# A gated recurrence over eight heads: one instruction for all heads instead of two woven halves

### Which function is being tuned?

```python
def rec_step(carry, inp):                       # H = 8 heads, DH = 32
    R, h = carry
    zt, kt, vt, bt = inp
    q_rec = softmax(h, axis=-1)
    v_old = einsum('bhij,bhj->bhi', R, kt)
    R = R + (bt * (vt - v_old))[..., :, None] * kt[..., None, :]
    h = zt + einsum('bhij,bhj->bhi', R, q_rec)
    return (R, h), h
R0, h0 = 0, 0
_, hs = lax.scan(rec_step, (R0, h0), (z, rk, rv, rbeta))   # 8 steps
```

### Which lines change?

All eight heads go through one recurrence: each VectorE instruction, each ScalarE exponential, each copy out of PSUM and each matmul covers eight heads (256 values of a row) instead of four (128). The two PSUM banks, before one for each half, are now used in turn by even and odd steps, so that the first sum of a step waits only for the copy of the step before last. The instructions woven in from other work keep their places.

```diff
-H_EXPS = 2 * (ROWS - 1)
+H_EXPS = ROWS - 1
...
-            def rec(t, half):
+            def rec(t):
...
-                hh = slice(half * HH, (half + 1) * HH)
-                p_, qd_, qr_, eh_, hmax_ = prod[:, hh], qd[:, hh], qr[:, hh], eh[:, hh], hmax[:, hh]
-                w_ = wprod[:, hh]
-                h_sum = h_ps[half][:, 0:HH * DH].rearrange("p (h d) -> p h d", h=HH)
+                p_, qd_, eh_, hmax_, w_ = prod, qd, eh[:], hmax[:], wprod
...
-                    wait(dve, z_summed[half], t * ROWS + i)
-                    a.did(V.tensor_tensor(zprod[:, hh, 0:m, :],
-                                          dots[:, hh, 0:m, 2 * i + 1].unsqueeze(3).broadcast_to([P, HH, m, DH]),
-                                          u[:, hh, 0:m, :], ALU.mult))
+                    wait(dve, z_summed, t * ROWS + i)
+                    a.did(V.tensor_tensor(zprod[:, :, 0:m, :],
+                                          dots[:, :, 0:m, 2 * i + 1].unsqueeze(3).broadcast_to([P, H, m, DH]),
+                                          u[:, :, 0:m, :], ALU.mult))
...
-                        dve.wait_ge(h_exp, t * H_EXPS + (2 * (i - 1) + half + 1))
-                        a.did(V.tensor_tensor(p_[:, :, 0:m + 1, :], rk[:, hh, 0:m + 1, :],
-                                              eh_.unsqueeze(2).broadcast_to([P, HH, m + 1, DH]), ALU.mult))
+                        dve.wait_ge(h_exp, t * H_EXPS + ((i - 1) + 1))
+                        a.did(V.tensor_tensor(p_[:, :, 0:m + 1, :], rk[:, :, 0:m + 1, :],
+                                              eh_.unsqueeze(2).broadcast_to([P, H, m + 1, DH]), ALU.mult))
...
-                        dve.wait_ge(h_summed[half], t * ROWS + (i + 1))
+                        h_sum = h_ps[i % 2][:, 0:HD].rearrange("p (h d) -> p h d", h=H)
+                        dve.wait_ge(h_summed, t * ROWS + (i + 1))
                         a.did(V.tensor_reduce(hmax_, h_sum, AX, ALU.max))
...
-                halves = rec(t, 0), rec(t, 1)
...
-                for k, _ in enumerate(halves[0]):
-                    next(halves[1], None)
+                for k, _ in enumerate(rec(t)):
...
-                def summed(half, src, m, last):
-                    for j in range(m):
-                        mm = T_.matmul(h_ps[half][:, 0:HH * DH], ident[:], src[:, half * HH:(half + 1) * HH, j, :],
-                                       start=(j == 0 and not last), stop=(j == m - 1 and last), skip_group_check=True)
+                def summed(i, src, last):
+                    for j in range(i + 1):
+                        mm = T_.matmul(h_ps[i % 2][:, 0:HD], ident[:], src[:, :, j, :],
+                                       start=(j == 0 and not last), stop=(j == i and last), skip_group_check=True)
                     return mm
...
-                    for half in range(2):
-
-                        pe.wait_ge(v_did[f"rec{half}"], t * STEPS[f"rec{half}"] + REC_Z(i))
-                        wait(pe, hs_copied[half], t * ROWS + i)
-                        summed(half, zprod, i + 1, False).then_inc(z_summed[half], 1)
-                    for half in range(2):
-                        pe.wait_ge(v_did[f"rec{half}"], t * STEPS[f"rec{half}"] + REC_P2(i))
-                        summed(half, prod, i + 1, True).then_inc(h_summed[half], 1)
+
+                    pe.wait_ge(v_did["rec"], t * STEPS["rec"] + REC_Z(i))
+                    wait(pe, hs_copied, t * ROWS + (i - 1))
+                    summed(i, zprod, False).then_inc(z_summed, 1)
+                    pe.wait_ge(v_did["rec"], t * STEPS["rec"] + REC_P2(i))
+                    summed(i, prod, True).then_inc(h_summed, 1)
...
-                            part = eh[:, half * HH:(half + 1) * HH]
-                            S.activation(part, part, ACT.Exp).then_inc(h_exp, 1)
+                        act.wait_ge(v_did["rec"], t * STEPS["rec"] + REC_EXP(i))
+                        S.activation(eh[:], eh[:], ACT.Exp).then_inc(h_exp, 1)
...
-                        S.copy(hs[:, i, half * HH:(half + 1) * HH],
-                               h_ps[half][:, 0:HH * DH].rearrange("p (h d) -> p h d", h=HH)).then_inc(hs_copied[half], 1)
+                    S.copy(hs[:, i], h_ps[i % 2][:, 0:HD].rearrange("p (h d) -> p h d", h=H)).then_inc(hs_copied, 1)
```

More of the change, by code:

```diff
@@ L24 @@
 H, DH = 8, 32
-HH = H // 2
-H_EXPS = 2 * (ROWS - 1)
+H_EXPS = ROWS - 1
 HD = H * DH
@@ L91 @@
 STEPS = dict(setup=20 + RSQRT + ROWS + 8, encode=9 + RSQRT, front=NORM + 6 + RSQRT, mix=8, dots=17, rkprep=2, rksum=4, rdots=15,
-             back=NORM + 2, gates=19, init=2, delta=14, rdelta=13, rec0=74, rec1=74, tail=NORM + 5)
+             back=NORM + 2, gates=19, init=2, delta=14, rdelta=13, rec=74, tail=NORM + 5)
 def is_first(t):
@@ L328, in build @@
         y_copied = sem("y_copied")
-        z_summed = [sem(f"z_summed{i}") for i in range(2)]
-        h_summed = [sem(f"h_summed{i}") for i in range(2)]
-        hs_copied = [sem(f"hs_copied{i}") for i in range(2)]
+        z_summed = sem("z_summed")
+        h_summed = sem("h_summed")
+        hs_copied = sem("hs_copied")
         out_stored = sem("out_stored")
@@ L346, in done @@
         def done(eng, stage, tiles):
-            for name in ("rec0", "rec1") if stage == "rec" else (stage,):
-                wait(eng, v_did[name], tiles * STEPS[name])
+            wait(eng, v_did[stage], tiles * STEPS[stage])
         @block.sync
@@ L645, in dot @@
                 a = stage("dots", t)
-                for half in range(2):
-                    wait(dve, h_summed[half], t * ROWS)
+                wait(dve, h_summed, t * ROWS)
                 for i in range(ROWS):
@@ L755, in r_delta @@
                 a.close()
-            def rec(t, half):
-                a = stage(f"rec{half}", t)
-                hh = slice(half * HH, (half + 1) * HH)
-                p_, qd_, qr_, eh_, hmax_ = prod[:, hh], qd[:, hh], qr[:, hh], eh[:, hh], hmax[:, hh]
-                w_ = wprod[:, hh]
-                h_sum = h_ps[half][:, 0:HH * DH].rearrange("p (h d) -> p h d", h=HH)
+            def rec(t):
+                a = stage("rec", t)
+                p_, qd_, eh_, hmax_, w_ = prod, qd, eh[:], hmax[:], wprod
                 def z_products(i):
                     m = i + 1
-                    wait(dve, z_summed[half], t * ROWS + i)
-                    a.did(V.tensor_tensor(zprod[:, hh, 0:m, :],
-                                          dots[:, hh, 0:m, 2 * i + 1].unsqueeze(3).broadcast_to([P, HH, m, DH]),
-                                          u[:, hh, 0:m, :], ALU.mult))
+                    wait(dve, z_summed, t * ROWS + i)
+                    a.did(V.tensor_tensor(zprod[:, :, 0:m, :],
+                                          dots[:, :, 0:m, 2 * i + 1].unsqueeze(3).broadcast_to([P, H, m, DH]),
+                                          u[:, :, 0:m, :], ALU.mult))
                     assert a.n == REC_Z(i)
@@ L779, in rec @@
                     if i == 0:
-                        a.did(V.tensor_reduce(qd_[:, :, 1:2], rk[:, hh, 1:2, :], AX, ALU.add))
+                        a.did(V.tensor_reduce(qd_[:, :, 1:2], rk[:, :, 1:2, :], AX, ALU.add))
                         yield
@@ L796, in rec @@
                         a.settle()
-                        a.did(V.tensor_tensor(w_[:, :, 0:m, 0:m], rdots[:, hh, 0:m, 0:m],
-                                              qd_[:, :, 1:m + 1].unsqueeze(2).broadcast_to([P, HH, m, m]), ALU.mult))
-                        a.did(V.reciprocal(qr_, qd_[:, :, 0]))
+                        a.did(V.tensor_tensor(w_[:, :, 0:m, 0:m], rdots[:, :, 0:m, 0:m],
+                                              qd_[:, :, 1:m + 1].unsqueeze(2).broadcast_to([P, H, m, m]), ALU.mult))
+                        a.did(V.reciprocal(qr[:], qd_[:, :, 0]))
                         yield
@@ L805, in rec @@
                         a.did(V.tensor_tensor(qd_[:, :, 1:m + 1], qd_[:, :, 1:m + 1],
-                                              qr_.unsqueeze(2).broadcast_to([P, HH, m]), ALU.mult))
+                                              qr[:].unsqueeze(2).broadcast_to([P, H, m]), ALU.mult))
                         yield
                         a.settle()
-                    a.did(V.tensor_tensor(p_[:, :, 0:m, :], ru[:, hh, 0:m, :],
-                                          qd_[:, :, 1:m + 1].unsqueeze(3).broadcast_to([P, HH, m, DH]), ALU.mult))
+                    a.did(V.tensor_tensor(p_[:, :, 0:m, :], ru[:, :, 0:m, :],
+                                          qd_[:, :, 1:m + 1].unsqueeze(3).broadcast_to([P, H, m, DH]), ALU.mult))
                     assert a.n == REC_P2(i)
@@ L820, in rec @@
                         a.settle()
-                        a.did(V.tensor_tensor(eh_, h_sum, hmax_.unsqueeze(2).broadcast_to([P, HH, DH]), ALU.subtract))
+                        a.did(V.tensor_tensor(eh_, h_sum, hmax_.unsqueeze(2).broadcast_to([P, H, DH]), ALU.subtract))
                         assert a.n == REC_EXP(i)
@@ L943, in iteration @@
```

(19 more changed lines are left out.)

### What does the profiler show before the change?

How to read it: one execution, slowest core, us unless ns; L and a number is a source line. 1 busy time by engine, 2 the same in 40 slices (tenths; PEclk the granted TensorE clock), 3 DMA queues, 4 the chain that set the end, 5 groups by cost and what they waited for, 6 DMA issues and landing times.

```text
span 3217.3 us, 32910 instructions
## 1 busy us (share of the span) xinstructions
PE 1937.4 (60%) x9586; PEld 1210.0 (38%) x9586; DVE 2833.0 (88%) x5343; ACT 768.4 (24%) x1648; POOL 480.4 (15%) x261
## 2 busy tenths in 40 slices
PE   2771856565674756566484656657485656658475
PEld 1440624335251523325161433525162332516161
DVE  1569899998989899998989999899999999899982
ACT  0340222222222222222222222222222222222212
POOL 0000030110303030030303012030303002030302
PEclk9875777787786877687787778779677768778687
DMA  2000020100202010110202011020201011020202
GB/s 64 0 0 0 1 53 1 35 22 6 52 4 53 0 44 13 24 33 4 53 4 53 0 31 26 4 53 4 53 0 48 9 24 33 3 53 3 53 4 57
DMA packets 66130, 78.59 MB, mean 24 GB/s; under 512 B 28639, under 2 KB 33024, under 8 KB 65794
## 3 DMA queue, kind: packets, MB, share of 16 engines
q1 hardware_dynamic: 66018, 77.51, 9.7%
HBM read 72.25 MB, written 5.24 MB: 24 GB/s over the span
## 4 chain that ended last, share of the span: by engine, by line
DVE 45%; issue 27%; PE 19%; ACT 5%; SPq 2%; DVEq 1%; DMA 0%; POOL 0%; ACTq 0%; POOLq 0%
PE h_ps L1126 10%; DVE dots L656 3%; DVE rdots L713 3%; PE ring_ps L1043 3%; DVE prod L790 3%; DVE qd L794 2%; DVE zprod L770 2%; DVE prod L809 2%; DVE ksum L625 2%; SPq L357 2%; DVE prod L652 2%; DVE hs L709 2%; DVE u L667 1%; ACT ex L1283 1%; DVE rk L680 1%
## 5 line engine op out<-in xcount | busy, mean ns | idle before, releaser
L440 POOL TENSOR_TENSOR gx<-xT,gb 128x512 f32<-128x512 f32 x256 | 479.7, 1886 | 2717.1 <-DMA gb<-g_rows 2273.9
L1126 PE MATMUL h_ps<-zprod,ident 128*128 128x128 f32 x2304 | 393.1, 343 | 343.4 <-DVE zprod L770 319.4
L1126 PEld LDWEIGHTS h_ps<-zprod,ident 128*128 128x128 f32 x2304 | 370.1, 253 | 430.6 <-issue 394.3
L1157 PE MATMUL l_pair<-gx,w 64*128 64x512 f32 x1024 | 344.9, 726 | 203.3 <-POOL gx L440 161.2
L1043 PE MATMUL ring_ps<-slowT,oT 64*128 64x256 f32 (+2 forms) x1024 | 329.8, 539 | 121.2 <-ACT kq L1284 109.0
L1334 ACT ACTIVATE hT<-l_pair 128x1024 f32<-128x1024 f32 x256 | 263.7, 1030 | 484.8 <-PE l_pair L1157 484.8
L1126 PE MATMUL h_ps<-prod,ident 128*128 128x128 f32 x2304 | 305.8, 290 | 104.5 <-DVE prod L809 104.5
L1126 PEld LDWEIGHTS h_ps<-prod,ident 128*128 128x128 f32 x2304 | 284.9, 202 | 120.1 <-DVE prod L809 119.8
L1366 ACT ACTIVATE eh<-eh 128x128 f32<-128x128 f32 x224 | 69.6, 311 | 1063.7 <-DVE eh L821 1063.7
L1170 PE MATMUL y_ps<-hT,w 128*64 128x512 f32 x1024 | 306.7, 680 | 0.1
L1043 PEld LDWEIGHTS ring_ps<-slowT,oT 64*128 64x128 f32 x1024 | 160.2, 217 | 233.9 <-ACT kq L1284 173.3
(11 more groups left out here) (185 smaller groups left out, 2769.8 us busy)
## 6 DMA issues: line engine op xcount, KB each, us to landing
gb<-g_rows SPq DMA_DIRECT2D x256, 256.0 KB, 4.0
out_h<-h_all SPq DMA_DIRECT2D x16, 256.0 KB, 2.9
prod<-in_dft SPq DMA_DIRECT2D x1, 1536.0 KB
w<-in_L_ffn_w SPq DMA_DIRECT2D x3, 512.0 KB
g_rows<-gT SPq DMA_DIRECT2D x16, 64.0 KB, 1.5
ex<-in_phase SPq DMA_DIRECT2D x1, 873.0 KB
u<-in_L_attn_slow_W SPq DMA_DIRECT2D x2, 324.0 KB
b2rows<-in_L_ffn_b SPq DMA_DIRECT2D x8, 4.0 KB, 2.0
```

The source lines that it names most:

```text
L440: pool.tensor_tensor(gx[e % 2][:], xT[:], gb[slot][:, e % CHUNK, :], ALU.mult).then_inc(gx_ready, 1)
L1126: mm = T_.matmul(h_ps[half][:, 0:HH * DH], ident[:], src[:, half * HH:(half + 1) * HH, j, :], start=(j == 0 and not last), stop=(j == m - ...
L1157: mm = T_.matmul(l1_ps[a], w1[rows, e, :], gx[e % 2][rows, :], start=True, stop=True)
```

### How fast was the old version?

| | |
|---|---|
| median of 3 runs | 3202.9 us (3200.78 to 3218.14) |
| profiled execution, own time | 3219.14 us |
| profiled execution, span | 3217.3 us |
| VectorE busy | 2833.0 us (88%), 5343 instructions |
| TensorE busy | 1937.4 us (60%), 9586 instructions |
| ScalarE busy | 768.4 us (24%), 1648 instructions |
| GpSimd busy | 480.4 us (15%) |
| mean granted TensorE clock | 0.768 |
| chain that ended last | VectorE 45%, issue 27%, TensorE 19%, ScalarE 5% |

### Faster or slower?

| | before | after |
|---|---|---|
| median of the runs taken together | 3207.95 us (3200.78 to 3218.14) | 3265.36 us (3264.02 to 3270.03) |
| profiled execution, span | 3217.3 us | 3262.1 us |
| VectorE busy, instructions | 2833.0 us, 5343 | 2797.7 us, 4159 |
| TensorE busy, instructions | 1937.4 us, 9586 | 1955.8 us, 7282 |

The account below looks back on a forecast made before the run. VectorE was taken to set the pace, waiting in later steps for TensorE's sums. VectorE's 0.5, shorter waits' 2.5 and the tile's end's 1 us made 4 us a tile, 64 us in all: 3140 us, range 3090 to 3190.

Parts of the forecast that it names:

- TensorE's sums: TensorE in the recurrence: merged sums remove 2.5 us of VectorE's waiting and 1 us at the tile's end, per tile.
- VectorE sets the pace: Recurrence: VectorE is busy for most of it and waits 86 us for TensorE's sums, 5.4 us a tile.
- A merged VectorE instruction saves 0.06 us: VectorE in the recurrence: one instruction instead of two saves about 0.06 us; 74 fewer a tile give 4.5 us.
- what goes back: VectorE's saving, per tile: 3 us lost to the longer exponential passage, perhaps another 1 us to settling; 0.5 us remains.
- settling: Between dependent VectorE instructions with no other work woven in: costs perhaps another 1 us a tile.
- The passage through the exponential gets longer: Row maximum to next product: 1.4 us merged against 1.13, losing 0.4 us in each of seven steps, 3 us a tile.
- A pass of 256 columns takes 0.17 us: TensorE's sums: 0.17 us replaces 0.23 for two 128-column passes; at eight rows the last sum falls from 3.7 to 2.7.
- The waits for the sums shrink by 2.5 us a tile: VectorE in the recurrence: shorter TensorE sums remove about 2.5 of the 5.4 us of waiting a tile.
- the tile's end: Where the last sum holds back the next tile's projections: the shorter sum saves 1 us a tile.
- The strongest way to a slower kernel: TensorE's shorter sums get the half clock, waits grow 1.5 us a tile, exponential chain bare: about 3225 us; slower 0.07.

### Why was the prediction wrong?

The forecast was 3140 us (3090 to 3190), with 0.84 for a faster kernel; measured were 3265 us against 3208, slower by 1.8%. The main cause: the two halves had covered each other's latencies in a chain that goes from VectorE to TensorE, back to VectorE, to ScalarE and back again. With one stream every hand-over is bare. VectorE waited 23.5 us more for the z sum, 18.1 us more for the second sum and 35.2 us more for the exponential, against 35.3 us of work saved.

The step of the forecast that failed most is TensorE's sums. Merging them was to give 3.5 us a tile, 56 us. With only the sums merged, and so with one signal for both halves, the kernel took 3274 us beside 3214: 60 us slower.

Part of the loss came by TensorE's clock. Since VectorE's product came later, TensorE stood idle longer in front of the second sum over four rows (1.87 instead of 1.20 us in the tile shown), and the mean granted clock in it was 0.57 instead of 1.00, most of it at the level of 1.2 GHz: 3.42 us for 1.99 us of work. The sum was slow like this in 14 of 16 tiles, where it had been in 1. This part is the larger one: the changed kernel with nothing but useless matmuls in TensorE's idle time took 3237 us, 28 us less than without them and 22 us more than the kernel before beside it (3215), so 28 to 35 of the 57 us hang on this clock. The other 22 us are what the bare hand-overs cost beyond the work saved.

These 22 us can be split with three kernels in which that sum was slow in only one or two tiles. Beside the kernel before, the one with the sums merged and extra matmuls was 28 us slower; the one with VectorE merged too, but the passage through the exponential in halves, 12 us; the one with everything merged and extra matmuls, 22 us. So the sums cost 28 us, VectorE's merging gave back 16, and the passage cost 10, each uncertain by about 10 us.

Point by point:

- *VectorE sets the pace and waits 86 us for TensorE's sums.* Right, and the reason why the forecast should have asked first when each signal comes, and only then how long each instruction lasts.
- *A merged VectorE instruction saves 0.06 us, 72 us in all, 8 us net after what goes back.* The size was off. Busy time fell by 35.3 us, 0.03 us for each of 1184 instructions (2833.0 - 2797.7, over 5343 - 4159). The 0.06 us hold where independent work follows: a product of 2048 elements took 2.29 us in the changed kernel too. But before, 2115 of the recurrence's 2368 instructions began while the one ahead was still in work, for the twin stood between an instruction and what depends on it; after, 687 of 1184 did. The overlap came to 171 us before and 39 after. With the sums merged in both, the kernel with VectorE merged as well (exponential apart) took 3226 us and the one with VectorE in halves 3274. Of these 48 us the merging itself is worth about 16, as above; the rest came with the clock. The 1 us a tile that the forecast set aside for settling had no row behind it and was not measured by itself; what the runs show in its place is this lost overlap.
- *The passage through the exponential gets longer, 1.4 us in all, which costs 3 us a tile (0.3 us in each of seven steps beside what merging saves there).* The length was right: 1.37 us from the maximum to the product (1629.78 to 1631.15), and 0.41 us of waiting in it. The wait rose by 35.2 us, 2.2 us a tile. With this passage alone back in halves the kernel took 3226 us, ratio 1.0042, and the exponential's wait was 7.6 us. But that took the clock along, for TensorE's idle time got shorter too: the sum over four rows was slow in only 2 tiles. Against the 3237 us of the changed kernel with extra matmuls, slow in 1, the passage's own price is about 10 us, where 0.3 us in seven steps of 16 tiles come to 34. That step was too dear.
- *A pass of 256 columns takes 0.17 us where two of 128 take 0.23.* Wrong, and the step that carried most of the gain. Sixteen passes of 256 columns took 3.62 us at the full clock, 0.226 us each; thirty-two of 128 took 3.74 us, 0.117 each. The sum over eight rows became 0.12 us shorter, not 1 us. I had drawn a line from 128 to 512 columns through a row of matmuls with 64 rows of weights, which run partly side by side: two started at 1579.82 and 1579.83 us, and each was in work for over 0.66 us. A row with 97 rows of weights was there to be read, in the encoder of the kernel before:

```profile
149.77 1.02 PE L995 MATMUL ring_ps<-kq,hs 97*128 97x512 f32 x2
150.62 1.04 PE L1002 MATMUL h_ps<-ident,kq 128*128 128x128 f32 x8
```

  The next group starts 0.85 us later, so a pass of 512 columns takes 0.43 us, nearly four times one of 128. The Trainium skill says the same in "TensorE: Matmul & The Clock Gate", section "Wait — 56ns, not 53.3ns?": back to back, matmuls start N / 2.4 GHz plus about 2.5 ns apart, so the columns are the cost and there is next to nothing to merge away. The Trainium skill's "FP8 and Floating Point Precision", section "TensorE Precision Notes", counts four passes of the array for true float32. The trace fits that: a float32 matmul stands in two records, so each would be two passes of the array; by the spacing of "TensorE: Matmul & The Clock Gate" in the Trainium skill these take, by estimate, 2 x (107 + 2.5) = 219 ns at 256 columns, and 226 ns were measured.
- *The waits for the sums shrink by 2.5 us a tile, the tile's end by 1 us.* Wrong in sign: the two waits grew from 86 to 127 us, 2.6 us a tile, and the stretch from a tile's last step to the next tile's first became only 0.1 us shorter. The forecast shortened the sums and left out that the halves' signals let VectorE begin in the middle of a sum: before, it began the next product for half 0 at 1635.53 us, while the z sum ran until 1637.06. With the kernel before changed in nothing but this (TensorE begins when both halves are ready and gives one signal for both, same matmuls, same banks) the time was 3280 us beside 3215, ratio 1.0207, and the waits were 82.3 and 57.3 us.
- *The strongest way to a slower kernel: TensorE idles more and is granted the half clock, 3225 us.* This is what happened, for another reason: the sums did not get shorter, VectorE's product came later. Its price was too low by 40 us, as the coarse signals had no term in it, and its chance of 0.07 was far too small for a mechanism of which the trace before already showed the sign: in 11 to 16 of the 16 tiles the z sums over five, six, seven and eight rows ran partly at 1.2 GHz there, as the one over five rows at 1632.99, with 4.07 us for 20 passes that take 2.5 at the full clock.

What stays open: how the 65 us of the kernel with coarse signals alone divide between the later start of the sums, their later signal and the clock. In the kernel with the sums merged the extra matmuls gave back 31 of 60 us. With signals alone the second sum over four rows was slow in only 4 of 16 tiles, but the one over three rows in 10, and no run repaired the clock there. The extra matmuls were not tried in the kernel before either, nor in the one with only the exponential in halves.

### What carries over to other kernels?

Two woven streams in a chain over several engines are worth more than the instructions they cost. Before merging them, list each hand-over and ask what the other stream does in that time; a merged sum gives its signal at the end, where half a sum gave it in the middle. And read a matmul's price by its columns, from rows with equally many rows of weights, before counting on fewer and wider ones.

### What did the runs show of the hardware?

A difference in idle time of well under a microsecond went with another clock. Before the second sum over four rows TensorE had been idle for 1.20 us (median) in the kernel before, and the sum was slow in 1 of 16 tiles; 1.71 us with the exponential in halves, slow in 2; 1.88 us after the change, slow in 14; 1.93 us with the sums merged alone, slow in 9. Idle time alone doesn't order these four fully. With eight useless passes in that idle time of the changed kernel the sum was slow in 1 of 16, and the whole kernel became faster by 28 us for it. The Trainium skill, "TensorE: Matmul & The Clock Gate", section "What's actually happening", says that the throttled state is the default and activity releases it; the runs with extra matmuls agree: with more work in front of it the sum kept the level of 2.4 GHz in 15 of 16 tiles instead of 2.

VectorE starts an instruction that depends on nothing in flight before the one ahead has ended: in the changed kernel a product ended at 1629.34 us, and the small instruction behind it had begun 0.09 us before that.

```profile
1628.12 1.22 DVE L764 TENSOR_TENSOR zprod<-dots,u 128x1024 f32<-128x1024 f32 x1
1629.25 0.16 DVE L498 TENSOR_SCALAR st<-st 128x8 int32<-128x8 int32 x1
```

Two products of 1024 elements took 2.35 us together, one of 2048 took 2.29. Merging independent neighbours therefore saves little, and where the next instruction depends on the merged one this overlap is lost.
